# The turned picture stored densely by two queues and gathered in natural order; four plane buffers

### Which function is being tuned?

```python
def layer(x):                          # the frame all four share
    xn    = layer_norm(group_norm(x))  # layer 3: group norm alone
    left  = (xn @ Wl) * sigmoid(xn @ Wlg) * mask      # 192 x 192 x 64
    right = (xn @ Wr) * sigmoid(xn @ Wrg) * mask      # layer 2: no mask
    gate  = sigmoid(xn @ Wog)
    out   = einsum('bikd,bjkd->bijd', left, right)    # layers 0, 1
    out   = einsum('bkjd,bkid->bijd', left, right)    # layers 2, 3
    # layers 0, 2: (norm(out) * gate) @ Wo ; layers 1, 3: (norm(out) @ Wo) * gate
    return x + ...
```

### Which lines change?

- Layer 1 turns its tiles into the upper half of `lr`, and the residual tiles of layers 1 to 3 load into its lower half.
- The turned picture goes to a DRAM tensor of its own, `turned_scratch` (half, half, channel, row, column), each partition's rows in one gapless piece. SP stores the first 8 rows of each half, ACT's queue the other 88.
- In phase a of layer 2, SP gathers tiles in pairs from there into natural order (runs of 96 numbers, 384 bytes), and writes each pair once more to `x_scratch` ("keep"), which later serves as the residual.
- The first matmul and the last addition of layer 2 handle the tile in one part.
- VectorE's wait for the stored picture moves from the start of phase a of layer 2 to just before the first write to `lr`.
- Phase b1 has four plane buffers for two; ACT's queue sends the main part of each, SP the tails. In layer 0 the first gates load after phase b1.
- A few steps at the start of phase b2 change places, and two clock-keeping matmuls are added there (not shown).

```diff
 PIECES = 6
-EARLY = 8
+EARLY = 4
 SUBS = ROWS * TILES
...
 LATE = 14
-RES_SLOT = (None, 48, 32, 32)
 T_SCALE = (1.0, 1.0, 1.0 / N, 1.0)
...
     gate_dram = nc.dram_tensor("gate_scratch", [TILES, P, TILE], F32).ap()
+    turned_dram = nc.dram_tensor("turned_scratch", [2, 2, C, HALF, HALF], F32).ap()
     t_f32 = nc.dram_tensor("t_scratch", [C, N * N], F32).ap()
...
         res_loaded, late_loaded = sem("res_loaded"), sem("late_loaded")
-        planes_stored = sems("planes_stored", 2)
+        planes_stored = sems("planes_stored")
         consts_loaded, params_loaded = sem("consts_loaded"), sem("params_loaded")
-        turned_stored = sems("turned_stored", 2)
+        turned_stored, natural_stored = sems("turned_stored", 2), sems("natural_stored", PAIRS)
...
-        turned = lr[:, 0:N * HALF].rearrange("p (j i) -> p j i", i=HALF)
+        turned = lr[:, N * HALF:2 * N * HALF].rearrange("p (j i) -> p j i", i=HALF)
+        def turned_rows(h, h2, first, behind):
+            return (turned_dram[h, h2, :, first:behind, :],
+                    turned[C * h:C * h + C, HALF * h2 + first:HALF * h2 + behind, :])
...
-        def column_parts(l, tile):
-            if l != 2:
-                return [tile]
-            return [tile.rearrange("p (r h i) -> p h r i", h=2, r=ROWS)[:, h, :, :] for h in range(2)]
-        def x_parts(l, tile):
-            if l != 2:
-                return [tile]
-            return [tile.rearrange("p (h r i) -> p h r i", h=2, r=ROWS)[:, h, :, :] for h in range(2)]
         slots = lr[:, :].rearrange("p (a f) -> p a f", f=TILE)
...
-            return x_all[:, n, :] if l == 0 else slots[:, RES_SLOT[l] + n, :]
-        def freed_slots(l, g):
-            main, tail = (2 * g - C // 4, C // 4) if l == 1 else (2 * g, C // 2)
-            pairs = [main] if main >= 0 else []
-            if g % 2:
-                pairs += [tail + g - 1] + ([C // 2 + g - 1] if l == 1 else [])
-            return [n for n in pairs if n < TILES]
+            return x_all[:, n, :] if l == 0 else slots[:, n, :]
+        def freed_slots(g):
+            return [2 * g] + ([C // 2 + g - 1] if g % 2 else [])
...
-            return 16 * sum(len(freed_slots(m, g)) for m in range(1, l + 1) for g in range(GROUPS) if (g >= LATE) == late)
+            return 16 * l * sum(len(freed_slots(g)) for g in range(GROUPS) if (g >= LATE) == late)
...
-            main = in_ring[:, 2 * g:2 * g + 2, :].rearrange("p a b -> p (a b)")
-            tail = cen[:, g, :]
+            s = g % RING
+            main = (in_ring[:, 0:2, :], in_ring[:, 2:4, :], xn[:, :, :], act_out[:, :, :])[s].rearrange("p a b -> p (a b)")
+            tail = cen[:, s, :]
             if l == 0:
...
-        def in_count(l):
-            return 16 * TURNS * (l - 1)
+        def plane_dram(l):
+            return t_dram(l).rearrange("(g d) (i j) -> g i d j", d=GROUP, j=N)
+        def planes_count(l, g):
+            return 48 * (l * (GROUPS // RING) + g // RING)
+        def in_count(l, s=0):
+            return 16 * TURNS * ((l > 1) + (l > 2) * (2 if s % 2 == 0 else 0))
...
+                def gather(n, s):
+                    for h in range(2):
+                        rows = turned_dram[h].rearrange("h2 c j i -> (h2 c) j i")[:, bass.ds(ROWS * n, 2 * ROWS), :]
+                        slot = in_ring[:, s:s + 2, :].rearrange("p a (r i) -> p (a r) i", r=ROWS)
+                        sp.dma_start(slot[:, :, HALF * h:HALF * h + HALF], rows).then_inc(in_loaded[s], 16)
+                def keep(n, i, s):
+                    sp.wait_ge(in_loaded[s], in_count(l) + 32 * (i + 1))
+                    sp.dma_start(two_tiles(scratch, n), in_ring[:, s:s + 2, :]).then_inc(natural_stored[s // 2], 16)
+                def step_gathering(n, i, s, ahead):
+                    if s % 2 and ahead >= RING + lead - 1:
+                        sp.wait_ge(used, l * TILES + n + lead + 1)
+                        sp.wait_ge(natural_stored[s // 2], 16 * (i + 2))
+                        gather(n + lead + RING - 1, s - 1)
+                    sp.wait_ge(a_gate, l * TILES + n + 1)
+                    sp.dma_start(gate_dram[n, :, :], gate_ring[:, s, :]).then_inc(gate_stored[s], 16)
+                    if s % 2 and ahead >= RING + 1:
+                        keep(n + RING + 1, i + (s + 5) // RING, (s + 1) % RING)
                 def step(n, i, s, ahead):
...
+                if l == 2:
+                    for n in range(0, RING, 2):
+                        gather(n, n)
+                    for n in range(0, RING, 2):
+                        keep(n, 0, n)
+                    sp.wait_ge(turned_stored[1], 16 * 4)
+                    for n in range(0, RING, 2):
+                        sp.wait_ge(used, l * TILES + n + 2)
+                        sp.wait_ge(natural_stored[n // 2], 16)
+                        gather(RING + n, n)
+                    keep(RING, 1, 0)
+                    over_tiles(sp, step_gathering, 2 * RING)
+                    return
                 if l:
...
             def load_residual(l, n, landed):
-                sp.dma_start(slots[:, RES_SLOT[l] + n:RES_SLOT[l] + n + 2, :], two_tiles(x_src(l), n))\
+                sp.dma_start(slots[:, n:n + 2, :], two_tiles(x_src(l), n))\
                     .then_inc(landed, 16)
...
-                dram = t_dram(l).rearrange("(g d) (i j) -> g i d j", d=GROUP, j=N)
+                dram = plane_dram(l)
                 for g in range(GROUPS):
-                    main, tail = plane_out(l, g % 2)
-                    sp.wait_ge(b1_main, l * GROUPS + g + 1)
-                    sp.dma_start(dram[g, 0:P, :, :], main).then_inc(planes_stored[g % 2], 16)
+                    _, tail = plane_out(l, g)
                     sp.wait_ge(b1_tail, l * GROUPS + g + 1)
...
                         sp.dma_start(dram[g, P:N, e::2, :], tail[TAIL * e:TAIL * e + TAIL, :, :])\
-                            .then_inc(planes_stored[g % 2], 16)
-                    for n in freed_slots(l, g) if l and g < LATE else []:
+                            .then_inc(planes_stored[g % RING], 16)
+                    if l and g < LATE:
+                        sp.wait_ge(b1_main, l * GROUPS + g + 1)
+                    if l == 2 and g == 0:
+                        for pair in range(PAIRS):
+                            sp.wait_ge(natural_stored[pair], 16 * TURNS)
+                    for n in freed_slots(g) if l and g < LATE else []:
                         load_residual(l, n, res_loaded)
-                    if g == LATE - 2:
+                    if l and g == LATE - 2:
                         for s in range(RING):
...
                     load_t(n, n)
+                for s in range(RING) if l == 0 else []:
+                    sp.wait_ge(gate_stored[s], 16 * TURNS)
+                for n in range(0, RING, 2) if l == 0 else []:
+                    load_gate(l, n, n)
                 for g in range(LATE, GROUPS) if l else []:
-                    for n in freed_slots(l, g):
+                    for n in freed_slots(g):
                         load_residual(l, n, late_loaded)
...
                     sp.wait_ge(b2_turned, TILES)
-                    quarters = scratch.rearrange("t (h2 c) (h f) -> h h2 c t f", h2=2, h=2)
-                    for part, tiles in enumerate((slice(0, EARLY), slice(EARLY, TILES))):
+                    for h2 in range(2):
                         for h in range(2):
-                            for h2 in range(2):
-                                rows = turned[C * h:C * h + C, h2 * HALF:(h2 + 1) * HALF, :]
-                                sp.dma_start(quarters[h, h2, :, tiles, :],
-                                             rows.rearrange("p (t r) i -> p t (r i)", r=ROWS)[:, tiles, :])\
-                                    .then_inc(turned_stored[part], 16)
+                            sp.dma_start(*turned_rows(h, h2, 0, ROWS * EARLY)).then_inc(turned_stored[0], 16)
                     sp.wait_ge(turned_stored[0], 16 * 4)
                 else:
                     stores = sum(1 for m in range(l + 1) if m != 1)
...
                 def centre(n, i, s):
-                    if l:
+                    if l == 2:
+                        pe.wait_ge(in_loaded[s // 2 * 2], in_count(l) + 32 * (i + 1))
+                    elif l:
                         pe.wait_ge(in_loaded[s], in_count(l) + 16 * (i + 1))
...
                     slot_free(pe, a_ve, base + n - 1)
-                    for z, x in zip(column_parts(l, ps[:, s % 2, 0:TILE]),
-                                    x_parts(l, in_ring[:, s, :]) if l else [x_all[:, n, :]]):
-                        mm = nc.tensor.matmul(z, w_centre[:, :], x, start=True, stop=True)
-                    mm.then_inc(a_z, 1)
+                    nc.tensor.matmul(ps[:, s % 2, 0:TILE], w_centre[:, :], in_ring[:, s, :] if l else x_all[:, n, :],
+                                     start=True, stop=True).then_inc(a_z, 1)
...
-                    act.wait_ge(in_loaded[s], in_count(l) + 16 * (i + 1))
```

(48 more changed lines are left out.)

### What does the profiler show before the change?

How to read it: one execution, slowest core, us unless ns; L and a number is a source line. 1 busy time by engine, 2 the same in 40 slices (tenths; PEclk the granted TensorE clock), 3 DMA queues, 4 the chain that set the end, 5 groups by cost and what they waited for, 6 DMA issues and landing times. The chain is left out here.

```text
span 1507.0 us, 43585 instructions
## 1 busy us (share of the span) xinstructions
PE 1283.4 (85%) x12934; PEld 788.4 (52%) x12934; DVE 1015.5 (67%) x2928; ACT 935.8 (62%) x2045; POOL 534.9 (35%) x490
## 2 busy tenths in 40 slices
PE   0799998699789998989970799999789788899898
PEld 0455554377544444765540566667455344467555
DVE  6577774268789997217980588851299899921587
ACT  0577774389677775228970688851399677722575
POOL 0355551035456554003540566630056300000355
PEclk9899999789999999999995899999999899999999
DMA  8011113458633332796659333339788544469798
GB/s 279 21 54 47 52 47 101 117 164 256 203 96 104 104 107 78 233 289 178 191 146 210 114 115 115 115 109 300 232 247 275 189 153 152 152 194 314 210 295 258
DMA packets 206501, 249.31 MB, mean 165 GB/s; under 512 B 29024, under 2 KB 196320, under 8 KB 206432
## 3 DMA queue, kind: packets, MB, share of 16 engines
q1 hardware_dynamic: 206432, 248.42, 53.7%
HBM read 139.83 MB, written 108.53 MB: 165 GB/s over the span
## 5 line engine op out<-in xcount | busy, mean ns | idle before, releaser
L1016 DVE SCALAR_TENSOR_TENSOR lr<-ps,mask,act_out 128x128 f32 (+5 forms) x1152 | 279.2, 311 | 53.3 <-ACT act_out L763 47.0
L1185 POOL TENSOR_TENSOR rstd<-ve,half_col 128x6 f32<-128x6 f32 x144 | 190.5, 1323 | 257.3 <-DVE ve L983 223.6
L1230 POOL TENSOR_TENSOR new_ring<-val,lr 128x384 f32<-128x384 f32 x96 | 103.2, 1075 | 396.9 <-issue 311.9
L528 PE MATMUL ps<-w_parts,val 64*128 64x256 bf16 (+1 forms) x1728 | 199.9, 310 | 19.0 <-DVE lr L1016 18.0
L763 ACT ACTIVATE act_out<-ps 128x384 f32<-128x384 f32 x384 | 176.0, 483 | 51.0 <-PE ps L538 34.1
L1218 POOL TENSOR_TENSOR val<-act_out,gate_ring 128x384 f32<-128x384 f32 x96 | 109.8, 1144 | 246.0 <-ACT act_out L838 208.3
L804 ACT ACTIVATE in_ring<-ps 128x768 f32<-128x768 f32 (+1 forms) x64 | 51.9, 811 | 189.7 <-PE ps L596 145.8
L815 ACT ACTIVATE cen<-ps 128x384 f32<-128x384 f32 x192 | 109.3, 569 | 73.2 <-PE ps L638 73.1
L739 ACT ACTIVATE cen<-ps,gn 128x384 f32<-128x384 f32 x144 | 83.8, 582 | 101.8 <-PE ps L483 99.2
L638 PE MATMUL ps<-in_ring,k 128*128 128x384 f32 x288 | 131.3, 540 | 13.6 <-DMA in_ring<-t_scratch 13.1
L596 PE MATMUL ps<-lr 64*128 64x192 f32 (+3 forms) x896 | 129.2, 335 | 12.9 <-DVE lr L1016 5.2
(11 more groups left out here) (110 smaller groups left out, 2691.2 us busy)
## 6 DMA issues: line engine op xcount, KB each, us to landing
gate_scratch<-gate_ring SPq DMA_DIRECT2D x192, 192.0 KB, 2.3
gate_ring<-gate_scratch SPq DMA_DIRECT2D x96, 384.0 KB, 3.7
in_ring<-x_scratch SPq DMA_DIRECT2D x144, 192.0 KB, 2.4
lr<-x_scratch SPq DMA_DIRECT2D x72, 384.0 KB, 4.6
in_ring<-t_scratch SPq DMA_DIRECT2D x144, 192.0 KB, 3.3
x_scratch<-new_ring SPq DMA_DIRECT2D x48, 384.0 KB, 3.2
t_scratch<-in_ring SPq DMA_DIRECT2D x48, 384.0 KB, 3.4
lr<-x SPq DMA_DIRECT2D x6, 1536.0 KB, 16.0
```

The costliest lines, as they stand in the source:

```text
L528: mm = nc.tensor.matmul(banks[h][:, :, 0:P], moving(x, s)[half(h), N * r:N * r + P], proj_weights(w, h)[:, 0:2 * P], start=start, stop=sto ...
L1016: ins = nc.vector.scalar_tensor_tensor(out5[:, h, lo // 2:hi // 2, :, m], ps[:, 4 + 2 * r + h, lo:hi].rearrange("p (a e) -> p a e", e=2), ...
L1185: nc.gpsimd.tensor_tensor(rstd[:, s % 2, :], ve[:, s % 2, :], half_col[:, :], ALU.pow)\
```

### How long did it take before?

| what | value |
|---|---|
| median of 3 runs | 1504.13 us |
| profiled execution: own time, span | 1509.19 us, 1507.0 us |
| PE busy | 1283.4 us (85%) |
| DVE busy | 1015.5 us (67%) |
| ACT busy | 935.8 us (62%) |
| POOL busy | 534.9 us (35%) |
| mean granted TensorE clock | 0.949 |
| DMA queue q1 | 206432 packets, 248.42 MB, 53.7% of the 16 engines' span |
| packets under 512 B | 29024 |
| `x_scratch<-lr`, 1920 KB each | x4, median 23.3 us to landing |
| `x_scratch<-lr`, 384 KB each | x4, median 5.7 us to landing |

### What was expected?

It took the handover to be bound by DMA, phase b2 of layer 2 by VectorE and the plane phases by PE. The sum was 1504 - 23 - 5 - 2 + 2 = 1476 us, between 1462 and 1491.

### Did it help?

Run time went down by 2.2%.

The changed kernel takes 1470.49 us (median of 4, 1468.17 to 1472.67), against 1504.06 us for the kernel before in the same measurement: a ratio of 0.9775 with a 95% interval of [0.9753, 0.9797], or 33.6 us less. The profiled execution took 1468.82 us, and the spans of the two traces lie 40.4 us apart (1507.0 and 1466.6 us), so the trace shows somewhat more gain than the timed runs.

A forecast was written before the change was run, and what follows sets the result against it.

The forecast's parts named there:

- The handover from layer 1 to layer 2: Between layers 1 and 2: storing in long pieces by two queues, with loads, norms and projections beneath, saves 23 us.
- The four plane buffers: In the plane phases (b1): PE is busy nearly throughout, so only the phases' tails shrink, about 2 us in all.
- The addition of layer 2 in one part: In phase b2 of layer 2, VectorE-bound: one full-width addition for two parts saves 10 us, of which 5 are counted.
- Phase a of layer 2: Third stream and 384-byte gathers fit, as PE is busy 166.16 of 180 us; 2 us charged for late pairs.
- The outcome named as the way to end slower: Small pieces and two hops make phase a of layer 2 DMA-bound, 180 us becoming about 225; 1520 us; slower 0.05.

### Why was the prediction right in its number and wrong in its main step?

The forecast was 1476 us, faster by 28; measured were 1470.49 us, faster by 33.6. The main cause of the measured gain is that phase b1, which multiplies the planes and stores them, no longer waits for its stores, and that phase b2, which reads them back by tiles, starts with fewer gaps of PE and mostly at the full clock. The plane phases became 17.5 us shorter in the traces, 13.8 of it in layer 0 alone (37.8 to 24.0 us), where ACT had waited 21.7 us for the stores of earlier planes and now waits 0.6. With two plane buffers in place of four the gain shrank from 2.25 to 1.71% of the time, with all plane stores on one queue to 1.7% (an interval that just overlaps), and with the old first steps of phase b2 to 1.67%. A kernel with all of these parts and the old handling of the picture was already 1.62% faster than before.

- **The handover from layer 1 to layer 2, forecast to give 23 us, gave 1.7.** This is the step that failed, twice over. First, the same 9.4 MB were expected to go out in 31 to 35 us, at 269 GB/s or somewhat more, the rate of a plane phase, once they left in long pieces. They took 45.4 us from the first issue to the last landing (48.5 before) and ran at 221 GB/s, against 212 in pieces of 768 bytes, with the DMA engines 0.97 busy. The length of the pieces was not the limit: packets of 768 bytes took 55 ns in the old store of the picture and 38 ns in the main plane stores of the changed kernel's layer 1. Each picture DMA reads 64 partitions, each main plane DMA 128, which is one difference of several; no run changes it alone, so the cause of the lower rate stays open. Second, norms and projections were to run in beneath the store. They did not: from the first centring matmul to the first gated write, 13.2 us passed in both kernels, after the store. They need the first tiles, which are read back from an early part of 0.8 MB, and this went out on SP's queue at the same moment as 8.7 MB on ACT's. Its 192 KB DMAs took 23.6 us in the median. With ACT's store held back until they had landed and the first pairs were gathered, they took 2.8 us, PE started 8.2 us after the last turn instead of 47.5, and the handover shrank by 6.6 us; the timed gain of that kernel, 0.4%, is within the noise. While both queues had work, 191 packets of 3,072 bytes went through in 32 us beside 192 packets of 33,792 bytes, which hold a DMA engine for 2.4 us on average. The Trainium skill ("DMA: Bandwidth & Descriptors", section "Queues, rings and completion order") states that each DMA engine goes round-robin between the queues that have work for it, and drains a whole packet, there some 9 to 17 descriptors, before it turns to the next. The trace agrees in that both queues got equal turns: from the second on, each early DMA of 192 KB landed 5 to 6 us after one of ACT's of 2112 KB.
- **The four plane buffers, forecast to bring about 2 us, brought most of 17.5 us together with the second queue.** The forecast read the plane phase of layer 3, where PE is busy for 62.81 of 63 us, and took it for all four. Layer 0's planes are bfloat16; there PE was busy for 25.19 of 37.8 us, and the phase was bound by the stores. The three float32 phases gave 3.8 us, more than the 2 forecast for all four but of its order. A part of layer 0's gain goes with the granted clock, 0.77 before and 0.96 after, and a part may come from its gates, which now load after the phase; no run takes that back.
- **The first steps of phase b2 had no term at all.** With their new order and two clock-keeping matmuls, these phases of layers 0, 1 and 3 are 3.6 to 4 us shorter in the traces. Taking both back made the four phases 7.0, 2.1, 4.1 and 2.5 us longer in a trace and cost 0.58%, some 8.7 us, in timed runs. In layer 3, VectorE had waited 1.17 us for the squares of tile 2 before it gave out the reciprocal of tile 1; PE was busy for 1.43 us in 4 there, and the granted clock was 0.50 in the next stretch of 4 us (the same level was seen in layers 0 and 1). The changed kernel holds 1.00 at these places in layers 0 and 3. Without the two matmuls, but with the new order, the clock fell to 0.50 in layer 0 and its phase took 3.0 us more; the time of that kernel, 0.979 of before, cannot be told from the 0.9775 of the changed one.
- **The addition of layer 2 in one part, forecast at 5 us, came near that.** One full addition takes 600 ns, two halves 401 ns each, and the phase is 6.4 us shorter than in the kernel with the old handling of the picture. Where the residual lies differs between the two as well, and no run separates that from the addition.
- **Phase a of layer 2 held, as forecast.** It got a third stream and gathers of 384-byte pieces, was charged 2 us, and changed by 0.1 (157.60 to 157.53 us) at a DMA share of 0.50. The outcome named as the way to end slower, 45 us more in this phase, did not come near. The small pieces do have a price: a 384-byte packet took 24 ns (15.9 bytes per ns), where the 1,536-byte packets of the same phase moved 23.4 bytes per ns; with the DMA engines half idle, the phase did not get longer by it. The Trainium skill (same page, "Specifications") gives 512 bytes as the least transfer for full rate, since below it the engine reads, modifies and writes. The trace agrees that 384-byte packets fall short of the full rate; by which mechanism, no run here shows.

So 21 us too much in one term were covered by some 15 us too little in the planes and by a missing term, the first steps of phase b2, of some 9 us by the timed runs and up to 16 by the traces. The number was close by offsetting errors, not by the argument.

### What carries over to other kernels?

Read each repeat of a stage by itself before one stands for all: the same loop was bound by PE in float32 and by its stores in bfloat16. Data that the next stage needs first must not only be issued first or on a queue of its own; it must have landed before a bulk transfer with large packets starts on any queue of the same DMA engines (2.8 us to landing in place of 23.6 here). And the first few steps of a pipelined stage are worth an order of their own, as a wait there is paid in every stage and can take the clock down with it.

### What was not expected of the hardware?

- The picture's stores to DRAM did not gain from size: 13.8 bytes per ns and engine in packets of 33,792 bytes, 14.0 in packets of 768. Plane stores in packets of 768 bytes ran at 20.
- Elsewhere a packet's time follows its size. The typical (median) packet of 384, 768, 1,536 and 3,072 bytes took 22, 36, 65 and 121 ns, and the shortest one of 33,792 bytes 1,251 ns. An estimate from these five: about 8 ns for each packet and 27 bytes per ns. Most of the picture's large packets took twice that, 2.6 us; why is open.
- Issuing costs add up: three stores a group took SP 1.93 us, more than PE, ACT and DVE needed for a bfloat16 group.
- Two queues with work got equal numbers of data packets through, so 0.8 MB in small packets took nearly as long as 8.7 MB in large ones: 37.3 us for the slowest of the early DMAs, 41.2 for the slowest of the large ones, and 2.8 us in the median for the early ones without the neighbour.
